# A four-layer graph transformer: programs written out for all 16 turns, PSUM banks chosen by turn, and the graph attention's normalised input made by GpSimd

## What was changed

Each engine's program is now a list of calls, one for each operation of each turn, with the waits between them written as constants. The order differs from turn to turn, and there are no empty steps. `BANKS` gives the PSUM bank of each product by turn. `hG` is made by GpSimd in two instructions, `g_n` and `g_h`, and the shift for it by GpSimd too; the gate's and the other operations are as they were. The evictions of the transposed graph probabilities (`gpt_copy`) are divided between ScalarE and VectorE by turn: 29 and 19 of the 48, where ScalarE had 32 and VectorE 16. Queries and keys of two graphs are still evicted by ScalarE. Weight remainders are made by VectorE for 20 of the 28 pieces (11 before) and by GpSimd for 8 (17 before); the rounded weights by ScalarE for 21 (20 before). The twelve warm-up transposes stand where there were thirty. `hM` has two buffers instead of one; the vectors are loaded by row in twelve DMAs instead of two.

```diff
-GAP = 2
-FIRST_STEP, STEPS_BEHIND = -3, 9
-WARM_UP = (12, 10, 8)
-SPLITS = [("ACT", -1, "DVE", 0), ("ACT", 0, "DVE", 0), ("ACT", 0, "DVE", 0),
...
+BANKS = {
+    "hT": (6, 5, 6, 1, 3, 6, 2, 4, 5, 3, 5, 7, 4, 5, 1, 5),
+    "qk0": (3, 1, 4, 5, 7, 5, 2, 7),
...
+    "s": ((4, 5), (2, 3), (4, 7), (2, 3), (1, 7), (1, 7), (2, 4), (2, 4), (2, 5), (1, 6), (1, 5), (3, 6), (3, 7), (2, 4), (2, 4), (3, 7)),
...
+    "gcT": (4, 0, 4, 2, 1, 7, 1, 7, 5, 1, 0, 5, 0, 2, 2, 0),
+}
...
-        hM = sb("hM", [128, D])
+        hM = sb("hM", [128, 2, D])
...
 # ScalarE
-                    act.activation(hG[:, n % HELD, :], x1[:, slot, :], ACT.Relu, bias=shift[:, 1, slot:slot + 1], scale=rstd[:, 1, slot:slot + 1]).then_inc(s["g_h"], 1)
...
 # VectorE
-                    dve.tensor_scalar(shift[:, 1, slot:slot + 1], mv[:, 1, slot, 0:1], rstd[:, 1, slot:slot + 1], -1.0, ALU.mult, ALU.mult).then_inc(s["g_shift"], 1)
...
 # GpSimd
+            def g_shift(n):
+                slot = n % B
+                pool.tensor_scalar(shift[:, 1, slot:slot + 1], mv[:, 1, slot, 0:1], rstd[:, 1, slot:slot + 1], -1.0, ALU.mult, ALU.mult).then_inc(s["g_shift"], 1)
+
+            def g_n(n):
+                slot = n % B
+                pool.tensor_scalar(hG[:, n % HELD, :], x1[:, slot, :], rstd[:, 1, slot:slot + 1], shift[:, 1, slot:slot + 1], ALU.mult, ALU.add).then_inc(s["g_n"], 1)
+
+            def g_h(n):
+                pool.tensor_scalar(hG[:, n % HELD, :], hG[:, n % HELD, :], 0.0, 0.0, ALU.max, ALU.add).then_inc(s["g_h"], 1)
...
+            pool.wait_ge(s["g_shift"], 2)
+            g_n(1)
+            xb(7)
+            pool.wait_ge(s["g_n"], 2)
+            g_h(1)
...
 # TensorE, some 30 lines of the list
+            pe.wait_ge(s["g_haug"], 10)
+            pt_ps(12)
+            pe.wait_ge(s["m_lo"], 16)
+            qk(2, 7)
+            qk(0, 7)
+            z_ps(0, 8)
+            pe.wait_ge(s["g_gadd"], 10)
+            qk(3, 7)
+            pe.wait_ge(s["pt"], 13)
+            z_ps(1, 8)
+            pe.wait_ge(s["g_h"], 11)
+            g_hT(10)
+            o_ps(11)
+            c_ps(12)
...
+            z_ps(0, 15)
+            z_ps(1, 15)
+            z_ps(2, 15)
+            pe.wait_ge(s["z_exp2"], 15)
+            gpt_ps(2, 14)
+            pe.wait_ge(s["gpt2_ACT"], 10)
+            gc_ps(14)
+            pe.wait_ge(s["z_exp1"], 16)
+            gpt_ps(1, 15)
+            pe.wait_ge(s["gc"], 15)
+            gcT_ps(14)
+            pe.wait_ge(s["z_exp0"], 16)
+            gpt_ps(0, 15)
```

More of the change, by code:

```diff
@@ L257, in graph_stack @@
+        w_in = {name: sem("w_in_" + name) for name in PIECES}
         block = ctx.enter_context(nc.Block())
@@ new lines, in g_h, with xf, g_prod, g_sigmoid @@
+            def g_h(n):
+                pool.tensor_scalar(hG[:, n % HELD, :], hG[:, n % HELD, :], 0.0, 0.0, ALU.max, ALU.add).then_inc(s["g_h"], 1)
+            def xf(n):
+                pool.tensor_tensor(x1[:, n % B, :], x1[:, n % B, :], hG[:, n % HELD, :], ALU.add)
+            def g_prod(n):
+                for i in range(2):
+                    last = pool.tensor_tensor(prod[:, i, :], th[:], vec_row(2 + i, n // B), ALU.mult)
+                last.then_inc(s["g_prod"], 1)
+            def g_sigmoid(n):
+                pool.tensor_scalar(gate[:, n % GATES, :], gate[:, n % GATES, :], 0.5, 0.5, ALU.mult, ALU.add)
@@ new lines, in _ @@
+            m_rstd(7)
+            pool.wait_ge(s["m_shift"], 7)
+            pool.wait_ge(s["m_hT"], 5)
+            m_h(6)
+            pool.wait_ge(s["m_rstd"], 8)
+            m_shift(7)
+            pool.wait_ge(vec_in[0][0], 16)
+            xb(0)
+            xb(1)
+            xb(2)
+            pool.wait_ge(s["m_shift"], 8)
+            pool.wait_ge(s["m_hT"], 6)
+            m_h(7)
+            xb(3)
+            xb(4)
+            pool.wait_ge(s["g_mv"], 1)
+            g_var(0)
+            pool.wait_ge(adj_in[1], 16)
@@ new lines, in _ @@
+            bias_mask(4)
+            pool.wait_ge(s["g_var"], 1)
+            g_rstd(0)
+            xb(5)
+            pool.wait_ge(s["g_rstd"], 1)
+            g_shift(0)
+            xb(6)
+            pool.wait_ge(s["g_shift"], 1)
+            g_n(0)
+            pool.wait_ge(s["g_mv"], 2)
+            g_var(1)
+            pool.wait_ge(s["g_n"], 1)
+            g_h(0)
+            pool.wait_ge(s["g_var"], 2)
+            g_rstd(1)
+            pool.wait_ge(s["g_h"], 1)
+            xf(0)
@@ new lines, in _ @@
+            s_exp(2)
+            act.wait_ge(s["qk"], 13)
+            qe(2, 2)
+            act.wait_ge(s["qk"], 14)
+            qe(0, 2)
+            act.wait_ge(s["pt_ps"], 3)
+            pt_copy(2)
+            act.wait_ge(s["qk"], 15)
+            qe(3, 2)
+            act.wait_ge(s["s_max"], 4)
+            s_exp(3)
+            act.wait_ge(s["qk"], 16)
+            qe(5, 2)
+            act.wait_ge(s["g_hT"], 1)
+            g_hi(0)
+            act.wait_ge(s["qk"], 17)
+            qe(4, 2)
@@ new lines, in _ @@
+            qe(0, 6)
+            act.wait_ge(s["s_max"], 12)
+            s_exp(11)
+            act.wait_ge(s["qk"], 40)
+            qe(4, 6)
+            act.wait_ge(s["gc_ps"], 8)
+            gc_copy(7)
+            act.wait_ge(s["g_hT"], 9)
+            g_hi(8)
+            qe(3, 6)
+            act.wait_ge(s["qk"], 41)
+            qe(5, 6)
+            act.wait_ge(s["pv_norm"], 8)
+            y_exp(7)
+            act.wait_ge(s["h_ps"], 9)
+            g_th(8)
+            act.wait_ge(s["qk"], 42)
@@ new lines, in elu_plus, with mixed @@
+            def elu_plus(n):
+                dve.scalar_tensor_tensor(ey[:], ey[:], 1.0, y[:], ALU.min, ALU.max).then_inc(s["w"], 1)
+            def mixed(n):
+                dve.scalar_tensor_tensor(ey[:], ey[:], -1.0, gate[:, n % GATES, :], ALU.add, ALU.mult).then_inc(s["mixed"], 1)
+            dve.wait_ge(x_in[0], 16)
+            m_stats(0)
+            dve.wait_ge(s["m_stats"], 1)
+            m_mv(0)
+            dve.wait_ge(s["m_mv"], 1)
+            m_var(0)
+            dve.wait_ge(x_in[1], 16)
@@ new lines, in _ @@
+            g_rest1(0)
+            dve.wait_ge(s["cT_hi"], 4)
+            rest_cT(3)
+            dve.wait_ge(s["x1"], 3)
+            g_stats(2)
+            dve.wait_ge(s["g_stats"], 3)
+            g_mv(2)
+            dve.wait_ge(s["g_th"], 2)
+            g_haug(1)
+            dve.wait_ge(s["s_ps"], 5)
+            s_max(4)
+            dve.wait_ge(s["g_sdT"], 1)
+            g_sdR(0)
+            dve.wait_ge(s["g_prod"], 2)
+            g_sd(1)
+            dve.wait_ge(s["o_ps"], 4)
+            attended(3)
@@ new lines, in _ @@
+            mixed(1)
+            dve.wait_ge(s["g_sd"], 5)
+            g_hi3(4)
+            dve.wait_ge(s["gc_ps"], 3)
+            gpt_copy(1, 3)
+            dve.wait_ge(s["g_hi3"], 5)
+            g_rest1(4)
+            dve.wait_ge(s["s_exp"], 8)
+            p_rden(7)
+            g_haug(4)
+            dve.wait_ge(s["p_rden"], 8)
+            p_norm(7)
+            dve.wait_ge(s["x2"], 2)
+            m_stats(9)
+            m_mv(8)
+            dve.wait_ge(s["cT_hi"], 7)
+            rest_cT(6)
@@ new lines, in _ @@
+            dve.wait_ge(s["z_small0"], 5)
+            z_max(0, 4)
+            dve.wait_ge(s["gate_ps"], 6)
+            g_gadd(5)
+            z_masked(2, 4)
+            dve.wait_ge(s["gcT_ps"], 3)
+            pv_norm(2)
+            dve.wait_ge(s["m_hi"], 9)
+            m_lo(8)
+            dve.wait_ge(s["m_hi"], 10)
+            m_lo(9)
+            dve.wait_ge(s["g_sd"], 6)
+            g_hi3(5)
+            g_stats(7)
+            dve.wait_ge(s["g_hi3"], 6)
+            g_rest1(5)
+            g_haug(5)
@@ new lines, in _ @@
+            p_norm(8)
+            dve.wait_ge(s["m_hi"], 11)
+            m_lo(10)
+            dve.wait_ge(s["gate_ps"], 8)
+            g_gadd(7)
+            dve.wait_ge(s["g_sdT"], 7)
+            g_sdR(6)
+            dve.wait_ge(s["z_small2"], 6)
+            z_max(2, 5)
+            elu_plus(4)
+            m_mv(11)
+            g_haug(6)
+            dve.wait_ge(s["g_prod"], 8)
+            g_sd(7)
+            dve.wait_ge(s["z_exp2"], 6)
+            pv_rden(5)
+            dve.wait_ge(s["z_ps1"], 7)
@@ new lines, in _ @@
+            z_masked(1, 6)
+            dve.wait_ge(s["d"], 5)
+            mixed(4)
+            dve.wait_ge(s["g_sd"], 8)
+            g_hi3(7)
+            m_var(11)
+            m_val(9)
+            dve.wait_ge(s["g_hi3"], 8)
+            g_rest1(7)
+            dve.wait_ge(s["z_small1"], 7)
+            z_max(1, 6)
+            dve.wait_ge(s["x2"], 5)
+            m_stats(12)
+            dve.wait_ge(s["gcT_ps"], 6)
+            pv_norm(5)
+            m_val(10)
+            dve.wait_ge(s["pt_ps"], 9)
@@ new lines, in _ @@
+            g_lo(9)
+            dve.wait_ge(s["x1"], 11)
+            g_stats(10)
+            dve.wait_ge(s["cT_hi"], 12)
+            rest_cT(11)
+            dve.wait_ge(s["g_stats"], 11)
+            g_mv(10)
+            p_norm(12)
```

(294 more changed lines are left out.)

3453 lines of the change are left out of this document (2747 added, 706 removed), and 22 rows, old and new, of tables (BANKS, s).

## The program it belongs to

```python
# x: (64, 128, 384) float32, adj: (64, 128, 128) bool. Four layers: L0, L2 attention with 6 heads of 64;
# L1, L3 graph attention with 12 heads of 32. "pair" below: L0 with L1, L2 with L3.
def attention(h):                                   # L0, L2
    q, k, v = heads(h @ Wq + bq), heads(h @ Wk + bk), heads(h @ Wv + bv)
    scores = einsum('bhqd,bhkd->bhqk', q, k) / sqrt(64) + where(adj, 0, -9e15)
    return einsum('bhqk,bhkd->bhqd', softmax(scores), v) @ Wf + bf

def graph_attention(h):                             # L1, L3
    p = einsum('bnd,ade->bane', h, W)
    th = tanh(p)
    z = th @ w_src + swap(th @ w_dst)
    z = where(z >= 0, z, 0.2 * z)
    z = softmax(where(~adj, -999.0, z))
    y = elu(einsum('banm,bame->bane', z, p) + b)
    gate = sigmoid(h @ H_w.T + H_b)
    return gate * y + (1 - gate) * h

x = x + attention(relu(layernorm(x)))
x = x + graph_attention(relu(layernorm(x)))
x = x + attention(relu(layernorm(x)))
x = x + graph_attention(relu(layernorm(x)))
```

## Baseline

| | before |
|---|---|
| device time, median of 3 | 326.03 us |
| span of the profiled execution, slowest core | 324.8 us (cores 318.9 to 324.8) |
| TensorE busy (matmul) | 278.7 us, 86% |
| VectorE busy | 266.0 us, 82% |
| ScalarE busy | 258.7 us, 80% |
| GpSimd busy | 200.6 us, 62% |
| chain that ended last | TensorE 41%, VectorE 37%, ScalarE 7%, DMA 5%, GpSimd 3% |
| mean granted TensorE clock, die 0 and die 1 | 0.950 and 0.953 |
| HBM read and written | 11.21 MB and 1.57 MB |

### Profiler output for the unedited kernel

How to read it: one execution, slowest core, us unless ns; L and a number is a source line. 1 busy time by engine, 2 the same in 40 slices (tenths; PEclk the granted TensorE clock), 3 DMA queues, 4 the chain that set the end, 5 groups by cost and what they waited for, 6 DMA issues and landing times.

```text
span 324.8 us, 7648 instructions; the slowest of 8 cores (318.9 to 324.8 us)
## 1 busy us (share of the span) xinstructions
PE 278.7 (86%) x2510; PEld 246.2 (76%) x2510; DVE 266.0 (82%) x1022; ACT 258.7 (80%) x885; POOL 200.6 (62%) x309
## 2 busy tenths in 40 slices
PE   4586799999999988889878999999999989869450
PEld 4586599898989876868668889898989869657240
DVE  2542557898989999999998967989898999997862
ACT  2554576699999987988999574999999999985981
POOL 3659247444638976797786688464556565563643
PEclk9799599999999997999999999999999999995956
DMA  6996805000000401010000000000000000000001
GB/s 153 231 261 198 247 7 112 0 2 1 3 2 0 110 3 38 0 39 0 4 0 2 3 0 2 1 2 3 0 2 25 3 27 24 3 25 2 24 24 48
DMA packets 15302, 13.26 MB, mean 41 GB/s; under 512 B 2080, under 2 KB 15008, under 8 KB 15008
## 3 DMA queue, kind: packets, MB, share of 16 engines
q1 hardware_dynamic: 15264, 12.79, 14.6%
HBM read 11.21 MB, written 1.57 MB: 39 GB/s over the span
## 4 chain that ended last, share of the span: by engine, by line
PE 41%; DVE 37%; ACT 7%; DMA 5%; SPq 4%; POOL 3%; issue 2%; POOLq 0%; ACTq 0%
PE psum L821 17%; PE psum L831 9%; DVE LG L602 6%; DMA LG<-w_hg 5%; ACT LG L446 3%; PE psum L865 3%; SPq L276 3%; DVE ey L744 2%; DVE ey L627 2%; PE psum L845 2%; PE psum L851 2%; DVE sd L648 2%; DVE psum L748 2%; DVE psum L762 2%; PE psum L814 2%
## 5 line engine op out<-in xcount | busy, mean ns | idle before, releaser
L446 ACT ACTIVATE LG<-LG,neg_max 128x128 f32<-128x128 f32 x192 | 74.3, 393 | 0.3 <-DVE neg_max L602 0.3
L350 POOL TENSOR_TENSOR prod<-th,vec 128x384 f32<-128x384 f32 x32 | 34.9, 1112 | 25.3 <-ACT th L481 25.3
L440 ACT ACTIVATE LA<-LA,neg_max 128x128 f32<-128x128 f32 x96 | 37.3, 392 | 10.1 <-DVE neg_max L595 10.1
L602 DVE CUSTOM_DVE_ANT_0 LG<-psum,LG 128x128 f32<-128x128 f32 x192 | 43.6, 282 | 0.0
L446 ACT ACTIVATION_READ_ACCUMULATOR LG<-LG,neg_max 128x1 f32 x192 | 36.7, 191 | 0.0
L865 PE MATMUL psum<-idf,LG 128*128 128x128 f32 x192 | 28.0, 284 | 5.1 <-ACT LG L446 4.7
L831 PE MATMUL psum<-hT_hi,w_hi 128*128 128x256 f32 x144 | 26.5, 293 | 1.3 <-issue 0.7
L865 PEld LDWEIGHTS psum<-idf,LG 128*128 128x128 f32 x192 | 22.2, 146 | 6.9 <-ACT LG L446 6.7
L821 PE MATMUL psum<-w_hi,gT_hi 128*128 128x384 f32 x96 | 24.7, 367 | 1.7 <-DVE gT_lo L758 1.5
L831 PE MATMUL psum<-hT_lo,w_hi 128*128 128x256 f32 x144 | 24.6, 280 | 0.0
L831 PE MATMUL psum<-hT_hi,w_lo 128*128 128x256 f32 x144 | 24.5, 279 | 0.0
(11 more groups left out here) (129 smaller groups left out, 893.0 us busy)
## 6 DMA issues: line engine op xcount, KB each, us to landing
stage<-w_qk SPq DMA_DIRECT2D x12, 192.0 KB, 6.9
vec<-vecs SPq DMA_DIRECT2D x2, 1152.0 KB, 12.2
x<-x SPq DMA_DIRECT2D x8, 192.0 KB, 7.3
out<-x SPq DMA_DIRECT2D x8, 192.0 KB, 1.9
stage<-w_vf SPq DMA_DIRECT2D x4, 288.0 KB, 4.1
stage<-w_hg SPq DMA_DIRECT2D x4, 288.0 KB, 4.3
QKT<-w_vf SPq DMA_DIRECT2D x2, 288.0 KB, 5.2
LG<-w_hg SPq DMA_DIRECT2D x2, 288.0 KB, 15.4
```

Of the source, the lines that this page charges most:

```text
L350: last = pool.tensor_tensor(prod[:, i, :], th[:], vec[:, pair, 2 + i, :], ALU.mult)
L440: last = act.activation(head, head, ACT.Exp, scale=-1.0, bias=neg_max[:, 0, h:h + 1], accum_out=rsum[:, h:h + 1])
L446: last = act.activation(head, head, ACT.Exp, scale=-1.0, bias=neg_max[:, 1, a:a + 1], accum_out=den[:, a:a + 1])
L602: last = dve.tensor_tensor_reduce(head, z[:, a % 4 * N:(a % 4 + 1) * N], head, -1.0, HUGE, ALU.add, ALU.min, neg_max[:, 1, a:a + 1])
```

## On the chip

New time over old: 1.0318, so slower.

The kernel took 336.65 us (median of 4 runs, 335.58 to 337.44) against 326.37 us for the kernel before in the same comparison: ratio 1.0318, 95% interval 1.0283 to 1.0352. It is 10 us slower, where 317 us had been forecast.

The account below looks back on a forecast made before the run. No engine alone was taken to bound the kernel where the change acts; TensorE was the floor, VectorE just below. Order and banks save 11 us, extra VectorE and GpSimd work costs 2: 326 - 11 + 2 = 317 us, 8 in 10 between 306 and 330.

Parts of the forecast that it names:

- The price of the two instructions: On GpSimd, the normalised input as a multiply-add (662 ns) and a max priced like gate (543 ns): 19.3 us together.
- A chain with slack.: Moving the normalisation to GpSimd gives next to nothing by itself, adding some 0.5 us of latency in a chain with slack.
- The gain from the order, 11 us in the sum: TensorE idle time saved by written-out order and banks: 5 us in the middle, 4 at the end, 2 at the start.
- The end, 4 us less idle in the sum: In the last 45 us, 4 of TensorE's 18.5 idle us saved; turns 14 and 15 still mostly one after the other.
- stays near 276: TensorE's busy time stays near 276 us, losing 18 warm-up transposes that waited for data anyway; it remains the floor.
- The shares of the engines: Busy times: ScalarE falls to about 247 us, VectorE rises to about 271 from 266, GpSimd goes to some 213.
- The way to the other side: In-order queues: late operations, such as GpSimd's products waiting for tanh, hold up other turns, 1 us each: 335 us; slower 0.17.

## Review

### Why the prediction was wrong

The main cause of the measured slowdown is a GpSimd instruction. The second of the two that make the graph attention's normalised input, a max with 0 and an add of 0, takes 1503 ns, not the 0.5 us of a multiply-add of the same size, and in every turn it stands between the normalisation and TensorE's transposes of its result. With a multiply-add in its place (which leaves out the ReLU) and nothing else changed, the new program took 1.0109 times the kernel before, where the change took 1.0318: 2.1 of 3.2 points, about 7 of 10 us. The rest belongs to the other parts of the change, the written-out order with its banks above all. The traces show that the new order loses 5 to 10 us in the last turn, whatever makes the normalised input, but no run undid that alone.

- **The price of the two instructions.** The prediction took the second from the row for the gate, a multiply-add of the same shape (543 ns), and had 19.3 us for both. They measured 12.5 and 24.8 us, 37.3 together. This step failed: it took a duration by shape and passed over the operation. Four forms of the ReLU on GpSimd took 1178 to 1508 ns at their medians, so every form with a max is slow. GpSimd's busy time came to 229.4 us, forecast 213; the second instruction, 1.0 us longer in each of 16 turns, is the size of the difference. The Trainium skill ("GPSIMD Engine Reference", section 4.1) says that one-input operations run "roughly line-rate" on GpSimd. The trace agrees for the multiply-add (512 ns, where VectorE's 128x384 operations took some 545) and disagrees for the max.
- **"A chain with slack."** The prediction said that moving the normalisation gives next to nothing and lengthens a chain with slack by 0.5 us. The slack was too small. In the kernel before, TensorE's waits for the normalised input were 0.4 us in all. With the move alone in the old order the kernel took 345.17 us, ratio 1.0529, and TensorE waited 14.7 us for the slow instruction; with the short multiply-add the same kernel took 1.0156, with 5.8 us of waits. In the changed kernel the way from the reciprocal root to the normalised input grew by 3.5 us a turn (1.4 to 4.9), not by 0.5, and TensorE waited 5.7 us in five waits, 1.2 us with the multiply-add. The 1.0 us more per turn cost 3.7 points, about 12 us, in the old order, and 2.1 points in the new one.
- **The gain from the order, 11 us in the sum.** This step failed too. The start was even better than forecast: TensorE is busy 32.8 us of the first 40, where it was 26.3. Between 120 and 200 us its idle time fell by 3.1 us, forecast 5. But the lead isn't kept; between 60 and 120 us it is idle for 4.7 us, where it was 1.4. At 60 us the new program is 87 matmuls ahead, and between 60 and 180 us it starts 909 where the old one started 1019. With a single GpSimd instruction for the normalised input it starts 935 there, and the kernel takes 1.0050 times the one before (1.0012 to 1.0088); with the ReLU on ScalarE in the new order it is 939, and 1.0204. Those two kernels are level with the old one or a little ahead at 260 us (2142 and 2132 matmuls started, 12 of them warm-ups, against 2130 with 30), and lose what they had gained in the last turn. So the written-out order gave no net gain in any division of the work that was tried.
- **The end, 4 us less idle in the sum.** Here the new order loses most. TensorE is idle for 20.2 us from 280 us on, where it was 18.5. From the end of the last turn's normalised input to the end of the span it is 32.4 us before (30.6 to 33.1 in the eight cores) and 38.9 us after (38.9 to 39.1). The old order with the move on GpSimd takes 32.7 us there with the max and 31.6 with the multiply-add. The new order takes 37.4 us with the multiply-add, 39.3 with a single instruction, and 42.4 and 41.8 with the ReLU on ScalarE and five or six buffers. So 5 to 10 us more come with the new order, whatever makes the normalised input. The old order reached this point at 292.4 us. The new one reached it at 286.5 us with a single instruction, at 289.6 with the ReLU on ScalarE and six buffers, and at 292.5 with the multiply-add (285.0 to 289.6 in the other seven cores); with the slow max it was 294.8, so no lead was left to pay with. Part of the way is seen: from the last products with tanh to VectorE's next row of scores it is 7.7 us instead of 3.9, as VectorE's list has masks and maxima of the turn before in between.
- **TensorE "stays near 276" us.** Measured 290.2, although it has 18 matmuls fewer. The sum counted idle time alone and held the busy time fixed. In the profiled executions TensorE's idle time even fell, from 46.1 to 43.6 us, and its busy time rose by 11.5. The mean clock fell from 0.950 to 0.919 on the profiled core, to 0.90 between 120 and 200 us (from 0.98) and to 0.69 in the stretch from 280 us on (from 0.79). With two levels, 2.4 and 1.2 GHz, 0.950 means a tenth of the span at the lower one, 0.919 a sixth; the transposes of the graph probabilities, for one, took 306 ns each instead of 284. How much of the time the clock cost, and how much it only followed from the waits, no run separated.
- **What the order did give.** Beside the old order with the same move it is better: 1.0318 against 1.0529 with the max, 1.0109 against 1.0156 with the multiply-add, though these last intervals overlap. It softens the damage of the move; it doesn't beat the old order without it.
- **The shares of the engines.** VectorE at 273.3 us (forecast 271) and ScalarE at 250.1 (forecast 247) came out near. They decided nothing: in the stretch from 60 to 180 us VectorE was busy 105.2 us where it had been 114.1, and ScalarE 93.6 where it had been 111.1.
- **The way to the other side.** The prediction named 335 us, by late operations holding up others in the queues, through GpSimd's wait for tanh. The nearness of the time is partly luck. Half of the way was right: a late GpSimd operation held up the rest. The wait it named went the other way, from 25.3 to 10.3 us. The late operation was the new one.

What stays open is which calls of the written-out order cost the time in the last turn, and which lose the matmuls between 60 and 180 us. In that stretch part of the second pair's weights are split and turn 8 begins, and in the changed kernel turn 2's graph attention reaches its normalised output at 140 us, where it had reached it at 119. No run undid one part of the order alone.

### What to carry to other kernels

Take the price of an instruction from a row with the same engine, shape and operation; where no row has the operation, it is a guess, and a range should say so. An order written out from assumed durations is only as good as the worst of them: look first at the new instruction's row beside the duration that was assumed for it, and change the operation alone in one run before looking at the order. A better start is worth nothing until the later windows show that the lead is kept, by kinds of matmul and not by their number alone, and until the length of the last turn, from a fixed operation to the end, is seen to be no longer than before.

### What the runs showed of the hardware

A GpSimd instruction on 128x384 float32 with one tensor input took 512 to 516 ns at its median as multiply and add of constants, 658 to 667 ns with the two factors read from columns, but 1502 to 1508 ns with a max and a second operation in either order, and 1178 ns with the max alone. The place in the program made no difference: the values are nearly the same in both orders (1502 and 1503 ns, 512 and 512 ns). It was not expected that the max would be the costliest of the 128x384 operations on this engine, above the adds and products of two tensors (1.0 to 1.1 us).
